# Second nucleus step: the row maximum's pass also copies the negated scores into SBUF, and the exponential runs there in place

## What was changed

In step A1 alone, VectorE's reduction becomes a tensor_scalar that multiplies the scores by -1, writes all of them into `e_rows` and accumulates their minimum (which is the negated maximum). ScalarE's exponential reads `e_rows` with a scale of -1 and writes it in place. TensorE's waits before it writes a PSUM buffer again, and before it leaves the stage, are on VectorE's pass (`maxed`) instead of the exponential. Step A0 stays as it was.

```diff
+            def exp_staged(t, b):
+                wait(act, maxed, SCO["A1"] + t + 1)
+                act.activation(E[:, bass.ds(t, 1), :], E[:, bass.ds(t, 1), :], ACT.Exp, bias=nmax[:, bass.ds(t, 1)],
+                               scale=-1.0, accum_out=zsum[:, bass.ds(t, 1)]).then_inc(exped, 1)
...
-            pipeline(act, (0, exp_a(SCO["A1"])))
+            pipeline(act, (0, exp_staged))
...
-            def scores_a(s0):
+            def scores_a(s0, read):
                 def step(t, b):
                     wait(pe, q_staged, s0 + t + 1)
-                    wait(pe, exped, s0 + t - 1)
+                    wait(pe, read, s0 + t - 1)
...
-                pipeline(pe, (0, scores_a(SCO[name])))
-                pe.wait_ge(exped, SCO[name] + NT)
+                score_read = exped if name == "A0" else maxed
+                pipeline(pe, (0, scores_a(SCO[name], score_read)))
+                pe.wait_ge(score_read, SCO[name] + NT)
...
                 def top_a(t, b):
                     wait(dve, scored, SCO[name] + t + 1)
-                    dve.tensor_reduce(one(nmax, t), [SC, TP][b][:, 0:N], AX.X, ALU.max, negate=True).then_inc(maxed, 1)
+                    dve.tensor_scalar(E[:, bass.ds(t, 1), :], [SC, TP][b][:, 0:N], -1.0, None, ALU.mult, ALU.min,
+                                      accum_out=one(nmax, t)).then_inc(maxed, 1)
```

## The program it belongs to

```python
def _adj_from_feats(Xa, W1, W2, W3):
    logits = (Xa @ W1) @ W2 @ (Xa @ W3).T          # 1354 x 1354
    idx  = argsort(-logits, axis=1)
    csum = cumsum(softmax(take_along_axis(logits, idx, axis=1), axis=1), axis=1)
    k_i  = sum(csum < 0.9, axis=1) + 1             # size of the nucleus of each row
    masked = where(rank < k_i, logits, -inf)
    return softmax(masked, axis=1)

for s in range(2):                                 # steps "A0" and "A1" in the kernel
    A  = _adj_from_feats(Xa, W1, W2, W3)
    Xf = Rf @ Xf;  Xb = Rb @ Xb;  Xa = A @ Xa      # Rf, Rb: the adjacency, scaled by row and by column sums
    Z  = Z + (Xf @ U1[s] + Xb @ U2[s] + Xa @ U3[s])
out = x + layernorm(X + Z)
```

## Where the time went without the edit

| what | value |
|---|---|
| median of 3 runs | 1096.87 us (1090.90 to 1098.43) |
| the profiled execution's own time, its span | 1093.42 us, 1091.4 us |
| busy over the span: PE, DVE, ACT | 929.3 us (85%), 716.4 us (66%), 451.7 us (41%) |
| busy from 730 to 763 us (score stage of A1): PE, DVE, ACT | 21.67, 18.57, 16.93 us of 33 |
| granted TensorE clock there, of full speed | 0.79 |
| the same from 763 to 870 us (search; PE multiplies the adjacency): PE, DVE, ACT | 101.82, 97.59, 97.11 us of 107; clock 0.98 |
| one exponential of a tile in that stage (L605) | 1.39 us, and 0.19 us to read the accumulator |

### Its profile

How to read it: one execution, slowest core, us unless ns; L and a number is a source line. 1 busy time by engine, 2 the same in 40 slices (tenths; PEclk the granted TensorE clock), 3 DMA queues, 4 the chain that set the end, 5 groups by cost and what they waited for, 6 DMA issues and landing times. The chain is left out here.

```text
span 1091.4 us, 13928 instructions
## 1 busy us (share of the span) xinstructions
PE 929.3 (85%) x4777; PEld 769.2 (70%) x4777; DVE 716.4 (66%) x1518; ACT 451.7 (41%) x798; POOL 38.8 (4%) x101
## 2 busy tenths in 40 slices
PE   4998999959899888998767899786999899853885
PEld 3787888849799887998645798674844455643774
DVE  4644468874466645777477833246989996947996
ACT  3203754525333242332543254235989711244333
POOL 0000000000000000000013000001000000000000
PEclk9998999989999989999766999897999999995998
DMA  8100000000000000000020200020322200000001
GB/s 332 61 1 1 24 1 1 1 0 2 1 1 0 20 1 1 1 0 3 11 53 27 80 1 0 20 78 15 107 79 72 61 27 27 0 1 1 1 0 51
DMA packets 41809, 31.64 MB, mean 29 GB/s; under 512 B 3154, under 2 KB 39708, under 8 KB 41756
## 3 DMA queue, kind: packets, MB, share of 16 engines
q1 hardware_dynamic: 41756, 30.97, 9.2%
HBM read 29.58 MB, written 1.39 MB: 28 GB/s over the span
## 5 line engine op out<-in xcount | busy, mean ns | idle before, releaser
L618 ACT ACTIVATE act_out<-e_rows,small 128x1354 f32<-128x1354 f32 x64 | 90.2, 1415 | 7.9 <-DVE small L1413 7.9
L811 PE MATMUL out<-feat,adj_t 128*128 128x256 f32 (+1 forms) x374 | 84.2, 385 | 1.5 <-DVE x_rows L1159 1.5
L811 PEld LDWEIGHTS out<-feat,adj_t 128*128 128x128 f32 x374 | 71.7, 192 | 12.8 <-DVE x_rows L1159 1.9
L964 PE MATMUL scores<-feat_fb,adj_strip 128*128 128x512 f32 x154 | 67.3, 593 | 0.9 <-ACT feat_fb L643 0.9
L1128 DVE TENSOR_TENSOR strip_lo_buf<-tmp,strip_hi_buf 128x1408 fp32r<-128x1408 f32 x22 | 35.8, 1626 | 33.8 <-ACT strip_hi_buf L496 33.8
L841 PE MATMUL out<-u_rows_a,adj_strip 128*128 128x256 f32 x242 | 55.6, 388 | 0.0
L964 PEld LDWEIGHTS scores<-feat_fb,adj_strip 128*128 128x128 f32 x154 | 29.1, 190 | 36.4 <-issue 34.9
L841 PE MATMUL out<-h_rows,adj_strip 128*128 128x256 f32 x242 | 53.9, 379 | 0.0
L1420 DVE SCALAR_TENSOR_TENSOR tmp<-e_rows,small 128x1354 f32<-128x1354 f32 x32 | 52.0, 1625 | 0.0
L841 PEld LDWEIGHTS out<-u_rows_a,adj_strip 128*128 128x128 f32 x242 | 46.5, 196 | 6.2
L635 ACT ACTIVATE e_strip<-e_rows,small 128x1354 f32 (+1 forms) x22 | 31.3, 1421 | 45.8 <-DVE kept_tile L1689 20.6
(11 more groups left out here) (371 smaller groups left out, 2241.7 us busy)
## 6 DMA issues: line engine op xcount, KB each, us to landing
adj_strip<-in_adjT SPq DMA_DIRECT2D x22, 704.0 KB, 4.7
adj_t<-in_adjT SPq DMA_DIRECT2D x11, 704.0 KB, 12.5
x_rows<-in_x SPq DMA_DIRECT2D x2, 512.0 KB, 4.0
tmp<-in_L_gnn_W_stack SPq DMA_DIRECT2D x2, 512.0 KB, 3.7
u_weights<-in_L_gnn_U SPq DMA_DIRECT2D x4, 256.0 KB, 3.4
out_rows<-y_rows SPq DMA_DIRECT2D x2, 512.0 KB
tmp<-in_L_gnn_U SPq DMA_DIRECT2D x2, 256.0 KB, 2.8
x_rows<-in_x SPq DMA_DIRECT2D x1, 384.0 KB, 5.3
```

Source lines behind the costliest of these rows:

```text
L618: act.activation(ACT_OUT[:, k % 2, :], E[:, t, :], [ACT.Relu, ACT.Sign][k % 2], bias=nudged[:, t:t + 1], accum_out=[relu_sum, sign_sum][k ...
L811: ins = pe.matmul(bank[:, 0:n], AT[:, j, cols(t)], features[:, j, 0:n], start=(j == 0), stop=(j == NT - 1))
L964: pe.matmul(t_bank(t), ADJ[:, (NT + t) % 2, j, :], FG[:, j, :], start=(j == 0), stop=False)
```

## Measured

The edit saved 1.2% of the run time.

The changed kernel took 1080.62 us (median of 4 runs, 1077.05 to 1083.87) beside 1095.91 us for the kernel before in 4 runs. The ratio of the two kernels is put at 0.9881, with a 95% interval of 0.9852 to 0.9909: some 13 us less, between 10 and 16. The profiled execution took 1083.87 us, with a span of 1081.8 us.

A forecast was written before the change was run, and what follows sets the result against it. The prediction took the score stage's ring of TensorE, VectorE and ScalarE as the bound, with no engine saturated. Its round gave 8.9 us at the high clock, expected as about 8 us: 1088.5 us, range 1082 to 1096 us.

The forecast's parts named there:

- the ring: Score stage of A1: each PSUM buffer goes round TensorE, VectorE, ScalarE; all three idle; 29.8 us for 11 tiles.
- The rival, TensorE's clock: Score stage: at its low clock TensorE bounds the stage and only about 3 us are gained; no separate chance given.
- the stage's gain: Score stage of A1: about 8 us expected, mostly at TensorE's high clock.
- The pass: VectorE's work per tile in the score stage: grows from 1.57 us to about 1.62 us.
- The way back to TensorE: Score stage: signalling in a buffer's round, some 0.2 us.
- The way from the first matmul to the pass: Score stage, with a fast TensorE: 1.64 us of a buffer's round.
- A buffer's round: Score stage, with a fast TensorE: 1.64 us to the pass, 1.62 us pass, 0.2 us signalling; 3.5 us for two tiles.
- the sum: Score stage: 10 x 1.74 + 1.62 us to the last pass's end; last exponential at 752.4 us, 8.9 us earlier.
- stretches at the low clock: Score stage: up to 2.77 us a tile from matmul to maximum, about 2.4 us occupying TensorE; mostly the high clock expected.
- All of it reaches the end: Behind the score stage: the whole gain of about 8 us should reach the kernel's end.
- hidden behind ScalarE's share of the search: Behind the score stage: TensorE's products start even earlier than the search, but its copies queue behind ScalarE's search share.
- strongest way to a loss: Score stage: pass from PSUM to SBUF at 3.0 us a tile, VectorE alone needing 33 us; about 1101 us.

## Looking back

### Why the prediction was right in its mechanism and short in its size

**The main cause.** TensorE's two PSUM buffers went round TensorE, VectorE and ScalarE; the change took ScalarE out of that round. With VectorE's copying pass and the exponential in place kept, and only TensorE's waits put back on the exponential, the kernel took 1093.33 us, the time of before (ratio 0.9993, 0.9976 to 1.0009), and the score stage was 29.1 us long (29.8 before); with the waits on the pass the stage takes 19.9 us, and the whole kernel's ratio is 0.9881 (0.9852 to 0.9909). The prediction's claim that the ring bounds the stage, while every engine in it idles, was right. Little of that idling is left for VectorE: its 11 passes of 1.57 us fill 17.2 of the 19.9 us.

**The rival, TensorE's clock, is a smaller part.** The granted clock over the stage rose from 0.81 of full speed to 1.00. With matmuls put into the old kernel's gaps its clock was 1.00 as well, and the stage shortened by 2.0 us, from 29.8 to 27.8; at that clock the shorter ring accounts for the other 7.9 of the 9.9 us. The Trainium skill says beside this, on the page TensorE: Matmul & The Clock Gate, section A second HAM failure mode: psum-queue depth-cycling, that short idles of TensorE between groups of matmuls, as it cycles through PSUM buffers, let its clock swing between its levels. The trace agrees: of two neighbouring stretches of the old stage, given below, the one that follows an idle of 1.06 us was granted 0.55, nearly all of it the lower level of 1.2 GHz, and the next one 1.00, which is 2.4 GHz. In the changed stage TensorE's longest idle between matmuls was 0.54 us, and it had 1.00 throughout. (Columns: the stretch, its us, busy us and instructions of PE, PEld, DVE, ACT and POOL, the clock, DMA share, GB/s.)

```profile
742.50:746.00 3.50, 3.50 (x9) 2.71 (x10) 1.39 (x2) 1.48 (x2) 0.58 (x2) 0.55 0.00 0
746.00:749.00 3.00, 1.17 (x6) 0.81 (x5) 2.33 (x2) 1.83 (x3) 0.58 (x2) 1.00 0.00 0
```

**The step that was mis-sized: the stage's gain, 8 us predicted, 9.9 measured.** The prediction added up the stage as a tile's round through two buffers (first matmul to pass, pass, way back to TensorE), and then took something off for the clock. About half of the 1.9 us that it missed lies in each.
- The pass was put at 1.62 us, from a tensor_scalar with an accumulator that reads SBUF. Reading PSUM and writing SBUF it took 1.57 us, the same as the plain reduction.
- The way back to TensorE was put at 0.2 us. Behind the pass that ended at 745.34 us the matmul began at 745.40 us, 0.06 us later. The way from the first matmul to the pass was put at 1.64 us and took 1.70, a little more. A buffer's round is 1.70, 1.57 and 0.06 us: 3.33 us, or 1.67 us a tile where 1.74 was reckoned. From the first pass to the last the stage took 16.6 us, not 17.4; with the shorter last pass and what follows it, about 1.0 us of the miss.
- From the 8.9 us that the sum gave at the high clock, about 0.9 was taken off for stretches at the low clock. The stage's matmuls had none: it was the gaps of the old ring that went, and the low clock with them. A stage whose gaps the change closes should have been priced at the clock of a busy stretch.

The prediction gave a chance of only 0.25 to a gain of over 1%; the ratio shows 1.2%.

**"All of it reaches the end" was right; whether there was more is open.** From the first pass to the end of ScalarE's marks the profiled executions took 254.3 us before and 243.6 us after, 10.7 us less: 9.9 us in the stage and 0.8 us behind it. TensorE's own start moved further than the search, since it leaves the stage behind the last pass and not the last exponential. The prediction dismissed that as hidden behind ScalarE's share of the search. With TensorE alone held back to the last exponential, the stretch from the stage's end to the end of ScalarE's marks was 224.45 us instead of 223.69, and ScalarE waited 1.8 us for TensorE in the middle of the search, which it doesn't in the changed kernel. But in the old kernel with its gaps filled TensorE also starts late, and the same stretch was 223.73 us; with the waits put back on the exponential it was 225.06. So 0.8 us is not clear of what this stretch takes from one kernel to another. One thing that moves it is the clock: the early start brought ScalarE to its copies behind the search 1.9 us sooner, and 1.2 of these were lost again, 1.0 of them in 16 matmuls that took 5.64 us at a clock of 0.64 instead of 4.62 us at 0.78.

**What the traces account for.** The 10.7 us lie inside the measured 10 to 16 us; the stage's 9.9 us alone are just short of it. The two profiled executions differ by 9.6 us, because the stretch ahead of the stage was 2.4 us longer in the changed one and the last part 1.3 us shorter. Neither is put down to the change: the last part took 105.6 us before and 104.3 us in the changed kernel, but 104.2 us with TensorE's waits put back, where the time was that of before, and 105.5 us with only its start behind the stage held back, where the gain was there. Whether the rest of the 13 us is more than such scatter isn't settled by these runs.

**The way to a loss did not come about.** The prediction's strongest way to a loss supposed a pass from PSUM into SBUF of 3.0 us; it took 1.57 us.

### What to carry to other kernels

When engines idle together round a pair of buffers, add up one buffer's round and ask which engine need not hold it: if a pass that already reads the buffer can leave a copy elsewhere at no cost, the buffer comes free a whole instruction sooner. Here a round of 3.33 instead of 5.00 us (both at full clock), with the higher clock that came along, made the stage a third shorter. Price the new round with durations of the same operand places, and at the clock that a stage without those gaps will have. An early start of the next work, as TensorE had it here, is a separate gain, to be measured by itself against more than one kernel's trace: the 0.8 us that it seemed to bring beside one of them were not there beside another.

### What the runs showed of the hardware that was not expected

- Writing all 1354 columns beside the accumulated minimum cost VectorE nothing: 1.57 us from PSUM to SBUF, as for the reduction alone, and less than the 1.62 us of the like pass that reads SBUF and writes uint8. ScalarE's exponential took 1.43 us in place in SBUF against 1.39 us from PSUM.
- The accumulator's read (0.08 us) adds no time of its own: behind the pass from 740.44 to 742.01 us it lies from 741.93 to 742.01 us, and the next pass starts at 742.03 us.
- Matmuls whose results nobody reads, put into the gaps of the old stage, took its clock from 0.81 to 1.00 and shortened it by 2.0 us; in the kernel's time that is not clear of the scatter (ratio 0.9989, 0.9968 to 1.0010).
- The same 16 matmuls of TensorE behind ScalarE's first copies took from 4.35 to 5.64 us in the five kernels, at a mean granted clock from 0.83 down to 0.64, each time shortly behind an idle of about 4.3 us.
